# Down projection by seven products of 2x2 blocks on eight Trainium2 cores

**Profiler page.** How to read it: one execution, slowest core, us unless ns; L and a number is a source line. 1 busy time by engine, 2 the same in 40 slices (tenths; PEclk the granted TensorE clock), 3 DMA queues, 4 the chain that set the end, 5 groups by cost and what they waited for, 6 DMA issues and landing times.

```text
span 3116.3 us, 41466 instructions; the slowest of 8 cores (3096.7 to 3116.3 us)
## 1 busy us (share of the span) xinstructions
PE 2845.6 (91%) x14816; PEld 1354.5 (43%) x14816; DVE 1396.3 (45%) x2388; ACT 859.3 (28%) x1375; POOL 148.2 (5%) x223
## 2 busy tenths in 40 slices
PE   5999999999987999999999999999966999398885
PEld 3455555555543444444444444444422444143332
DVE  5333444444444677655555555555541111223323
ACT  3433334333432113233333323333321000300000
POOL 0000000000000000000000000000000000000000
PEclk9999999999999999999999999999987999699997
DMA  9621221222042543111111111111124222355665
GB/s 232 125 35 36 41 48 25 50 39 37 13 78 73 199 170 142 41 41 48 41 48 41 41 48 46 43 41 51 27 68 132 102 102 83 113 208 206 212 235 174
DMA packets 95606, 275.46 MB, mean 88 GB/s; under 512 B 41904, under 2 KB 53168, under 8 KB 79024
## 3 DMA queue, kind: packets, MB, share of 16 engines
q1 hardware_dynamic: 60864, 143.19, 14.4%
q0 software_dynamic: 25904, 107.07, 14.0%
q10 hardware_dynamic: 8640, 22.55, 2.2%
HBM read 224.64 MB, written 81.79 MB: 98 GB/s over the span
## 4 chain that ended last, share of the span: by engine, by line
PE 78%; DMA 12%; DVE 4%; issue 3%; ACT 2%; SPq 0%; DVEq 0%; ACTq 0%; POOL 0%; POOLq 0%
PE ps L1152 33%; PE ps L1052 14%; PE ps L1220 11%; PE ps L1061 7%; PE ps L1131 6%; DMA ys<-AT 6%; DMA WDS<-wdT 3%; DMA CF<-ys 2%; PE ps L1100 2%; PE ps L1111 2%; DMA CF<-x 1%; PE ps L1084 1%; ACT PR L861 1%; DVE CF L796 1%; DVE AT L773 1%
## 5 line engine op out<-in xcount | busy, mean ns | idle before, releaser
L1152 PE MATMUL ps<-AT,WS 128*128 128x512 bf16 x2816 | 641.7, 381 | 11.2 <-DVE FX L684 6.2
L1220 PE MATMUL ps<-BB,AT 128*128 128x512 bf16 x2048 | 466.7, 390 | 140.2 <-DVE SM L754 106.0
L1152 PE MATMUL ps<-HD,WS 128*128 128x512 bf16 x2112 | 485.6, 380 | 1.9 <-DVE XO L610 1.9
L1052 PE MATMUL ps<-AT,WQK 128*128 128x512 bf16 x2048 | 462.6, 379 | 0.0
L1152 PEld LDWEIGHTS ps<-AT,WS 128*128 128x128 bf16 x2816 | 276.4, 98 | 347.7 <-issue 19.3
L1220 PEld LDWEIGHTS ps<-BB,AT 128*128 128x128 bf16 x2048 | 204.1, 100 | 399.7 <-issue 172.4
L1152 PEld LDWEIGHTS ps<-HD,WS 128*128 128x128 bf16 x2112 | 206.9, 98 | 252.4 <-issue 4.3
L1052 PEld LDWEIGHTS ps<-AT,WQK 128*128 128x128 bf16 x2048 | 195.4, 98 | 215.6
L561 DVE TENSOR_REDUCE STT<-ps 128x1 f32<-128x640 f32 (+4 forms) x256 | 177.9, 735 | 185.6 <-PE ps L1088 137.5
L581 DVE COPY PT<-ps 128x1024 bf16<-128x1024 bf16 (+2 forms) x176 | 96.4, 578 | 329.7 <-PE ps L1100 329.6
L1061 PE MATMUL ps<-WV,AT 128*128 128x512 bf16 x1024 | 232.4, 380 | 1.1 <-DMA WV<-wl 1.1
(11 more groups left out here) (100 smaller groups left out, 2663.2 us busy)
## 6 DMA issues: line engine op xcount, KB each, us to landing
AT<-zTs SPq DMA_DIRECT2D x32, 1408.0 KB, 11.7
WR<-wgu SPq DMA_DIRECT2D x44, 512.0 KB, 4.1
zTs<-ZB POOLq DMA_DIRECT2D x88, 256.0 KB, 3.6
CF<-x SPq DMA_DIRECT2D x16, 1024.0 KB, 12.8
WQK<-wl POOLq DMA_DIRECT2D x32, 512.0 KB, 5.3
XO<-x SPq DMA_DIRECT2D x16, 1024.0 KB, 5.1
x1s<-XO POOLq DMA_DIRECT2D x16, 1024.0 KB, 4.2
ys<-AT POOLq DMA_DIRECT2D x32, 512.0 KB, 5.4
```

The source lines that it names most:

```text
L1052: ins = e.matmul(o, w[:, k * P:(k + 1) * P], h1T(k, q * 512, 512), start=(k == 0), stop=(k == NKE - 1))
L1152: ins = e.matmul(bank(u, b), wset(n, w, k), moving(p, m, k), start=(k == 0 and m not in "547"), stop=(k == 7), skip_group_check=True)
L1220: ins = e.matmul(ps0[:, (st % 2) * 1024 + n * 512:(st % 2) * 1024 + (n + 1) * 512], AT[:, lo:lo + P], wd_ap(kt)[:, n * 512:(n + 1) * 512], ...
```

**Starting point.**

| | before |
|---|---|
| median of 3 runs | 3120.48 us (3120.46 to 3125.18) |
| profiled execution, its own time | 3117.8 us |
| span of its slowest core | 3116.3 us (all cores: 3096.7 to 3116.3) |
| TensorE busy | 2845.6 us, 91% of the span |
| VectorE busy | 1396.3 us, 45% |
| ScalarE busy | 859.3 us, 28% |
| matmuls of the down product (L1220) | 2048 + 768 |
| moved by DMA | 275.46 MB, mean 88 GB/s |

**Computes.**

```python
def _layernorm(x, axis=-1, eps=1e-5):
    m = jnp.mean(x, axis=axis, keepdims=True)
    v = jnp.var(x, axis=axis, keepdims=True)
    return (x - m) / jnp.sqrt(v + eps)
def _qlinear(x, wq, scale):
    W = (wq.astype(jnp.float32) - ZERO_POINT) * scale[:, None]
    return jnp.einsum('bsd,hd->bsh', x, W)
...
x = x + _layernorm(_attn(_layernorm(x), w_qkv, w_out))
h = _layernorm(x)
z = silu(_qlinear(h, wq_gate, s_gate)) * _qlinear(h, wq_up, s_up)
x = x + _layernorm(_qlinear(z, wq_down, s_down))
```

**Change tried.** The down product is done as the gate and up products are: for a pair of row tiles and a pair of 512-wide column blocks, seven products of 22 matmuls each (one for each pair of hidden tiles) take the place of eight. For this VectorE writes z as seven block sums (two blocks as they are, five sums, `dve_zsum`), and each z product loads its own 704 KB. Weights come in 44 slices of 256 KB: ScalarE converts one to four blocks of bfloat16 (`act_dset`), VectorE makes the five sums in four operations, the first 1024 wide and the others 512, the last two in place (`dve_dsum`). Eight slices are made during the FFN's last units. Units 0, 7 and 8 of 16 run slice by slice over k with six products in six banks, and the second half's slices overwrite the first half's behind unit 7; the other units run product by product. Pass one stores its scaled blocks; in pass two (units 8 to 15) the second half's blocks stay in SBUF, the first half's are read back, ScalarE normalises and VectorE adds to x1, which is held in XF. The statistics are taken by bn_stats. The diff, cut; the tables of waits for the special units (`pe_unit_down`'s other branch, `pe_bank_by_k`) are left out.

```diff
+NDN = 16
+BYK = (0, 7, 8)
...
+def dn_order(n):
+    return (6, 3, 2, 1, 5, 4, 7) if n == 7 else (3, 2, 1, 5, 4, 7, 6)
+def dn_pair(n):
+    return n if n < 8 else 15 - n
+def dn_tiles(n):
+    tp = dn_pair(n)
+    st = 8 * (tp // 4) + tp % 4
+    return st, st + 4
...
+        XF = [placed("XF0", 2048, F32, 22528), placed("XF1", 2048, F32, 0)]
...
+        def block_free(e, n, b):
+            if n:
+                e.wait_ge(e_st, 4 * n - 4 + (3, 1, 2, 4)[b])
+            if 1 <= n <= 8:
+                e.wait_ge(y_w[b], 16 * n)
+            elif n > 8:
+                e.wait_ge(o_rdy, 8 * (n - 9) + (4 if b < 2 else 8))
...
+        def sync_raw(e, i):
+            if i == 0:
+                e.wait_ge(h2_mm, NST)
+            if i < 3:
+                e.wait_ge(fw_cv, 2 * NHT)
+            else:
+                e.wait_ge(wd_cv, i - 2)
+            e.dma_start(RAW[i % 3][:], wd_d[i // 22, i % 22]).then_inc(raw_ld[i % 3], 16)
+        def sync_z(e, n, m):
+            tp, s = dn_pair(n), ZSLOT[n, m]
+            src = zs_d[tp // 4, :, 4 * ZBLK[m] + tp % 4]
+            if n == 0 and m == 3:
+                e.wait_ge(f_mm, 7 * (NUNIT - 2))
+                e.wait_ge(z_w[0], 48 * NPAIR)
+            elif (n, m) == (4, 3):
+                e.wait_ge(z_w[1], 48 * NPAIR)
+            old = z_before(n, m)
+            if old is not None:
+                e.wait_ge(d_mm, dn_mm(*old) if (n, m) != (8, 6) else dn_mm(8, 7))
+                if old == (7, m):
+                    e.wait_ge(d_mm, dn_mm(8, 7))
+            if 9 <= n and ZSLOT[n, m] < 4 and old[0] == 7:
+                e.wait_ge(d_mm, dn_mm(8, 7))
+            if (n, m) == (0, 7):
+                e.dma_start(ZZ[s][:, 0:1408].rearrange("p (k c) -> p k c", c=P),
+                            src[:, 0:11, :]).then_inc(zz_ld[s], 16)
+                e.wait_ge(f_mm, 7 * NUNIT)
+                e.dma_start(ZZ[s][:, 1408:2816].rearrange("p (k c) -> p k c", c=P),
+                            src[:, 11:22, :]).then_inc(z5_ld, 16)
+            else:
+                e.dma_start(ZZ[s][:].rearrange("p (k c) -> p k c", c=P), src).then_inc(zz_ld[s], 16)
...
+            for n in range(8, NDN):
+                pool_x1(e, n, 0)
+                for t in range(2):
+                    pool_y(e, n, t)
+                e.wait_ge(o_rdy, 8 * (n - 8) + 4)
+                e.dma_start(out_d[rows(dn_tiles(n)[0]), :], XF[0][:]).then_inc(out_w[0], 16)
+                pool_x1(e, n, 1)
...
+        def pool_x1(e, n, t):
+            last = n == NDN - 1 and t == 1
+            if last:
+                e.wait_ge(d_mm, dn_mm(n, 4))
+            elif t == 1:
+                e.wait_ge(out_w[0], 16 * (n - 7))
+            elif n == 8:
+                e.wait_ge(d_mm, dn_mm(8, 7))
+            else:
+                e.wait_ge(out_w[1], 16 * (n - 8))
+            e.dma_start(XF[last][:], x1_d[rows(dn_tiles(n)[t]), :]).then_inc(x1_ld[last], 16)
+        def pool_y(e, n, t):
+            if n == 8:
+                e.wait_ge(wd_cv, 44)
+            else:
+                e.wait_ge(o_rdy, 8 * (n - 9) + 4 * t + 4)
+            for i in range(2):
+                e.dma_start(YF[2 * t + i][:], y_d[rows(dn_tiles(n)[t]), 512 * i:512 * i + 512]
+                            ).then_inc(y_ld[2 * t + i], 16)
...
+        def dve_zsum(e, u):
+            n, p = u // 2, u % 4 // 2
+            zb, zs = ZB[p], ZS[p]
+            e.wait_ge(z_rdy, 4 * n + 4)
+            e.tensor_tensor(zs[:, 0:1024], zb[:, 0:1024], zb[:, 1024:2048], ALU.add).then_inc(zs_rdy, 1)
+            z4 = zb[:].rearrange("p (a c) -> p a c", c=512)
+            e.tensor_tensor(zs[:, 1024:2048].rearrange("p (a c) -> p a c", c=512), z4[:, 1:3, :],
+                            z4[:, 0:4:3, :], ALU.subtract).then_inc(zs_rdy, 1)
+            e.tensor_tensor(zs[:, 2048:2560], zb[:, 0:512], zb[:, 1536:2048], ALU.add).then_inc(zs_rdy, 1)
...
+        def dve_dsum(e, i):
+            s = SL[i % 22]
+            s2 = s[:].rearrange("p (a c) -> p a c", c=512)
+            e.wait_ge(wd_cv, i + 1)
+            e.tensor_tensor(s[:, 2048:3072], s[:, 0:1024], s[:, 1024:2048], ALU.add).then_inc(wd_rdy, 1)
+            e.tensor_tensor(s[:, 3072:3584], s[:, 0:512], s[:, 512:1024], ALU.add).then_inc(wd_rdy, 1)
+            e.wait_ge(wd_rdy, 4 * i + 2)
+            e.tensor_tensor(s2[:, 2], s2[:, 2], s2[:, 1], ALU.subtract).then_inc(wd_rdy, 1)
+            e.tensor_tensor(s2[:, 3], s2[:, 3], s2[:, 0], ALU.subtract).then_inc(wd_rdy, 1)
...
+        def dve_unit(e, n):
+            e.wait_ge(e_b, n + 1)
+            e.wait_ge(d_mm, dn_mm(n, 2))
+            e.tensor_tensor(CX[:], CX[:], dbank(n, 2), ALU.subtract).then_inc(e_w, 1)
+            if n >= 9:
+                dve_final(e, n - 1, 1)
+            e.wait_ge(e_w, n + 1)
+            e.wait_ge(d_mm, dn_mm(n, 1))
+            block_free(e, n, 3)
+            e.tensor_tensor(CY[:], CX[:], dbank(n, 1), ALU.add).then_inc(e_t, 1)
+            e.wait_ge(e_t, n + 1)
+            e.wait_ge(d_mm, dn_mm(n, 5))
+            e.tensor_tensor(CX[:], CX[:], dbank(n, 5), ALU.subtract).then_inc(e_x, 1)
+            block_free(e, n, 1)
+            dve_scaled(e, n, 1, dbank(n, 5))
+            dve_block_stats(e, n, 1)
+            e.wait_ge(e_x, 3 * dn_plain(n) + 1)
+            e.wait_ge(d_mm, dn_mm(n, 4))
+            e.tensor_tensor(CX[:], CX[:], dbank(n, 4), ALU.add).then_inc(e_x, 1)
+            block_free(e, n, 2)
+            dve_scaled(e, n, 2, dbank(n, 4))
+            dve_block_stats(e, n, 2)
+            e.wait_ge(e_x, 3 * dn_plain(n) + 2)
+            e.wait_ge(d_mm, dn_mm(n, 7))
+            e.tensor_tensor(CX[:], CX[:], dbank(n, 7), ALU.add).then_inc(e_x, 1)
+            e.wait_ge(e_x, 3 * dn_plain(n) + 3)
+            dve_scaled(e, n, 0)
+            dve_block_stats(e, n, 0)
+            if n >= 9:
+                dve_final(e, n, 0)
+            e.wait_ge(d_mm, dn_mm(n, 6))
+            e.tensor_tensor(CY[:], CY[:], dbank(n, 6), ALU.add).then_inc(e_6, 1)
+            e.wait_ge(e_6, n + 1)
+            dve_scaled(e, n, 3)
+            dve_block_stats(e, n, 3)
...
+        def dve_final(e, n, t):
+            c, i = LN["f"], 2 * (n - 8) + t
+            st = dn_tiles(n)[t]
+            last = n == NDN - 1 and t == 1
+            e.wait_ge(e_st, 4 * n + 3 + t)
+            e.wait_ge(f_n, 4 * i)
+            e.bn_aggr(c["mv"], BNS[:, 24 * st:24 * st + 24]).then_inc(f_va, 1)
+            dve_shift(e, c, f_rs, i + 1)
+            e.tensor_tensor(c["nm"], c["nm"], nmx[st], ALU.add).then_inc(f_nm, 1)
+            e.wait_ge(x1_ld[last], 16 if last else 16 * (i + 1))
+            for b, y in enumerate(final_blocks(t)):
+                x = XF[last][:, 512 * b:512 * b + 512]
+                e.wait_ge(f_n, 4 * i + b + 1)
+                e.tensor_tensor(x, x, y, ALU.add).then_inc(o_rdy, 1)
+        def final_blocks(t):
+            return [YF[2 * t][:], YF[2 * t + 1][:], CB[2 * t][:], CB[2 * t + 1][:]]
...
+        def act_dset(e, i):
+            j = i % 22
...
+            elif i >= 22:
+                e.wait_ge(k_mm, j + 1)
+            e.add(SL[j][:, 0:2048], RAW[i % 3][:], m128_t).then_inc(wd_cv, 1)
...
+            for i in range(8, 22):
+                act_dset(e, i)
+            for n in range(NDN):
+                if n == 7:
+                    for i in range(22, 36):
+                        act_dset(e, i)
+                e.wait_ge(d_mm, dn_mm(n, 3))
+                block_free(e, n, 0)
+                e.copy(CX[:], dbank(n, 3)).then_inc(e_b, 1)
+                if n in BYK:
+                    e.wait_ge(d_mm, dn_mm(n, 2))
+                    block_free(e, n, 2)
+                    e.copy(C21[:], dbank(n, 2)).then_inc(e_m2, 1)
+                    e.wait_ge(e_t, n + 1)
+                    e.wait_ge(e_12, BYK.index(n) + 1)
+                    e.copy(CX[:], dbank(n, 1)).then_inc(e_m1, 1)
+                if n == 7:
+                    for i in range(36, 44):
+                        act_dset(e, i)
+                if n >= 9:
+                    act_final(e, n - 1, 1)
+                if n >= 8:
+                    act_final(e, n, 0)
+            act_final(e, NDN - 1, 1)
...
-            for nh in range(2):
-                e.wait_ge(wd_ca, 22 * (nh + 1))
-                e.wait_ge(wd_cd, 22 * (nh + 1))
-                for st in range(NST):
-                    i = nh * NST + st
-                    e.wait_ge(zz_ld[i % 3], 16 * (i // 3 + 1))
-                    if i >= 2:
-                        e.wait_ge(yc, i - 1)
-                    for kt in range(NHT):
-                        for n in range(2):
-                            lo = (i % 3) * 6144 + kt * P
-                            ins = e.matmul(
-                                ps0[:, (st % 2) * 1024 + n * 512:(st % 2) * 1024 + (n + 1) * 512],
-                                AT[:, lo:lo + P], wd_ap(kt)[:, n * 512:(n + 1) * 512],
-                                start=(kt == 0), stop=(kt == NHT - 1))
-                    ins.then_inc(d_mm, 1)
```

(175 more changed lines are left out.)

380 lines of the change are left out of this document (221 added, 159 removed).

**Predicted.** Bounds in turn: TensorE's down matmuls, its idle behind weight conversions and z loads, and the norm's DRAM round trip in the second pass. 3120 - 106 - 105 - 20 + 20 gives about 2909 us, range 2870 to 2965.

**Effect.** The kernel now needs 5.3% less time.

| | before | changed |
|---|---|---|
| undisturbed executions | 3118.4 to 3125.2 us | 2952.97 and 2954.32 us |
| ratio to before | | 0.9471 (95% interval 0.9455 to 0.9487) |
| profiled execution, its own time | 3117.8 us | 2952.97 us |
| span of its slowest core | 3116.3 us | 2951.4 us |
| matmuls of the down product | 2816 | 2464 |

The median over all five executions of the changed kernel, 3256.19 us, says nothing of the change: in three of them the cores of one die had a granted clock of 0.85 to 0.89 for reasons outside the program (the kernel before had such executions too), and comparisons leave such executions, or such cores of one, out. The kernel is 165 us faster where 211 us were forecast; its 2953 us lie inside the forecast range of 2870 to 2965.

A forecast was written before the change was run, and what follows sets the result against it.

The forecast's parts named there:

- Fewer matmuls take 106 us off: Down product: 16 units of 154 matmuls, 2,464 in all, at 0.216 us take 532 us instead of 638.
- About 35 of 140 us idle stay, so 105 us go: Down product: early-made slices hide most of TensorE's idle behind weight conversions (106.0 us) and z loads (34.1 us).
- The z sums hide in VectorE's slack: FFN: three z sums per two units, 0.684 us or less each, hidden as VectorE is busy 460 of 790 us.
- The loop through XF0 needs about 35 us a unit against 33.3; with clock dips 20 us are given back: Second pass: one-tile buffer goes through load, add, store twice a unit, with 7.0 us for the x1 load.
- Clock: Second pass: clock dips, counted together with the XF0 loop in the 20 us given back.
- The tail shrinks by 20 us: After the last matmul: 26 us shrink by about 20 us, since only a 256 KB store follows the last sums.

**Why the prediction was right in direction and 46 us too hopeful.**

The main cause of the 165 us is that TensorE no longer stands still ahead of the two passes of the down product. Before it waited 51.9 and 54.1 us for 44 converted weight tiles each time; now the wait for slices is 4.5 us in all. With only the slice-by-slice start undone the kernel took 2999.2 us against 2953.0, so this start alone holds 46 us (51 by the ratio to the kernel before, which ran beside it); 38 us more of the gaps stay away even then, because slices are made while TensorE still works on the FFN or on unit 7. Second come 352 matmuls fewer, which measured 39 to 46 us in place of 76: run with an eighth product's matmuls added, the kernel took 2988.7 to 2997.8 us.

Point by point:

- *Fewer matmuls take 106 us off.* Too much by 31 us: the busy time of the down product fell by 75 us (629.4 to 554.8), which is 352 matmuls at 0.216 us (76). The forecast set 2,464 matmuls at 0.216 us against 638 us for the 2,816 of before. That 638 adds two groups of rows that overlap (629.4 is right), and 21 of the 629 us are what matmuls took beyond 0.216 us each; that did not go away, it is 23 us now, 13 of them in the loop below. Nor does TensorE's saving arrive in full: 176 more matmuls cost 38 us in the first pass and only about 8 in the second, as TensorE was waiting there anyway.
- *About 35 of 140 us idle stay, so 105 us go.* Idle time is 66.3 us, of which 34.6 us are the second pass's loop (29.3 for VectorE's sum L961 and 5.3 for ScalarE's copy L1240, which both stand behind the additions of x1; forecast under another term) and 31.7 us the rest. Right, though the 31.7 us hold a wait of 8.5 us that was not foreseen: two banks for unit 0 are freed only when the FFN's last products are evicted (`ZB`, L823).
- *The z sums hide in VectorE's slack.* Right. From 1500 to 2290 us VectorE's busy time rose from 460 to 516 us and TensorE stayed busy for 790.00 of 790 us.
- *The loop through XF0 needs about 35 us a unit against 33.3; with clock dips 20 us are given back.* **This is the step that missed most.** The loop (x1 load, addition, store, twice a unit through one buffer) was named, and its size was wrong. The chain of the changed kernel shows one turn:

```profile
2722.27 9.60 DMA YF<-ys
...
2735.55 5.01 DMA out<-XF
2741.08 7.76 DMA XF<-x1s
...
2752.07 8.59 DMA out<-XF
2762.24 15.00 DMA YF<-ys
...
2780.92 4.16 DMA out<-XF
```

  From 2722.3 to 2762.2 us is one unit, 40 us. At the start of each turn the read of y and the x1 load are issued together and the later of them lands after 8 to 16 us, where the prediction had 7.0 us for the load alone and no read of y. Units 9 to 15 and the product before them took 286 us for work of 238 (1,100 matmuls at 0.216), so 48 us were lost and not 20. That is on the slowest core. Without the x1 load the kernel took 2905 us and the second pass 277 to 278 us on all cores; with z loads cut to an eleventh it took 2908 us in its best execution, the second pass 276 to 280 us, and the x1 load 5.2 us instead of 7.5. The second pass of the changed kernel was 325 us on that core and 312 to 317 on the others, so the loop costs 47 us there and 34 to 39 elsewhere. Both its own load and the z traffic beside it are needed for that: with x1 left out DMA was as busy (share 0.80) and TensorE was not held. Loads and stores of half the size (ratio 0.9469, where the changed kernel has 0.9471) or the reads of y issued first (0.9550) brought at most 8 us of it.
- *Clock.* Of the 20 us given back, 12 are seven units of 35 instead of 33.3 us, which leaves 8 for clock dips. The granted clock of TensorE in the second pass was 0.93; without the x1 loads it was 0.99, and with little z as well. The changed kernel has stretches at 1.2 instead of 2.4 GHz behind its stops of 4 to 12 us: in the 4 us that follow a stop of 3.7 us the granted clock was 0.50 and 9 matmuls ran, in 4 us at a clock of 1.00 it was 20 (2796 and 2721 us). So the loop's 48 us are 34.6 us of stops and 13 us by which those 1,100 matmuls were slow (250.98 us busy for 238). The Trainium skill, "TensorE: Matmul & The Clock Gate", section "What's actually happening", states two settings of the clock gate, half rate and full rate; the trace agrees, with 0.50 where TensorE had stood still (2675 to 2726 us of before).
- *The tail shrinks by 20 us.* It shrank by 6.7 us (33.4 to 26.7; the forecast read 26 us for before from a row that began at 3090 us, but the last matmul ended at 3082.9). GpSimd issues in the program's order, and the last tile's x1 load stood behind the store of the tile before it. The end of the changed kernel's chain:

```profile
2927.51 0.70 DVE XF L1054
2929.30 7.18 DMA XF<-x1s
2936.65 0.70 DVE XF L1054
```

  The load starts 4.6 us after the last matmul, though the product that its buffer waits for had ended near 2908.7 us, and then lasts 7.2 us. Without the x1 loads the tail was 22.2 us on all eight cores, against 26.5 to 32.7, so this load costs 4 us and more. An earlier start of it was not tried.
- *Not in the sum:* the FFN's matmuls ended 9.8 us sooner. On the core of the trace they had begun 1.1 us sooner, and TensorE's waits within the FFN fell from 12.8 to 8.0 us: in the kernel before, a copy of ScalarE out of PSUM (`FX`, L901) stood behind its conversion of one of the first weight tiles, and TensorE waited 3.6 us for it. The remaining 3.9 us were not separated; slow matmuls are among them: behind that wait 16 took 5.3 us where 3.6 is usual.

Added by stage this reads: 106 us for the gaps, 11 in the first pass (38 of matmuls less 27 of new waits), 32 in the second pass, 7 in the tail and 10 in the FFN, which is 165 but for rounding. Against the forecast, the loop is short by 28 us, the slow matmuls outside it and the overlapping rows by 18, the tail by 13, while the FFN gave 10 and the idle time 3 that were not forecast: 46 in all. That the time lies in the range at all owes something to these two: without them it would be about 2966 us, and the range ended at 2965. That the second pass gained at all is the norm's new arrangement: with an eighth product's matmuls added, so the same 1,408 as before, it took 315 to 327 us against 353 to 358. What part of that is the y that now stays in SBUF, and what the z loads by product, was not separated.

The Trainium skill, "DMA: Bandwidth & Descriptors", section "Issuing engines are not separate DMA queues", says that transfers started by different engines run on the same 16 DMA engines and interleave. This case agrees: cutting the loads that SyncE issues took GpSimd's x1 load from 7.5 to 5.2 us and its reads of y from 10.4 to 5.9 us.

**What to carry to other kernels.**

Price a buffer's loop of load, use and store at the DMA load that the new kernel will have, and with every transfer that a turn waits for: latencies of a less busy stage and a single load made it 35 us where it was 40. Where such a loop is slower than the compute beside it, compute saved there is worth little (8 of 38 us here), which one run with the work put back shows; splitting or reordering the same bytes brought at most 8 us, while removing bytes from the loop or from beside it brought 34 us and more. Count what a saved matmul is worth by its full-clock distance, and not against a busy time that holds slow ones. A wait for "all weights ready" ahead of a pass is worth breaking up twice over: a start on the first slice, and preparation behind the work of the pass before.

**What the runs showed of the hardware.**

- A transfer's size said little of its time while the engines were shared: 512 KB landed in 6.5 us (in the kernel with XF0 in halves, share 0.88), 1024 KB in 7.5 us and 256 KB, issued behind the latter, in 10.4 us, the last two at a DMA share of 0.81 and 262 GB/s. With the z traffic cut (share 0.48, 175 GB/s) these two took 5.2 and 5.9 us. A weight slice of 256 KB, usually 3.0 us, took 13.3 us when its load was issued just after five z loads.
- A DMA share of 0.80 did not by itself hold TensorE: with the x1 load left out it ran at a clock of 0.99 and was busy for 237.48 of 240 us.
- VectorE's bfloat16 sums of 1024 columns took 687 ns and those of 512 columns 419 to 426 ns, more than half; ScalarE converted 128x2048 uint8 in one operation in 1991 ns, where two of 128x1024 took 2288 ns.
